# Attention scores from fp32 operands, without the high/low split of u, and a later copy of the attention's sum

### What is the reference?

```python
q, k, v = (proj(Wq), proj(Wk), proj(Wv))
scores = jnp.einsum('bhld,bhmd->bhlm', q, k) * E ** (-0.5)
attn = jax.nn.softmax(scores, axis=-1)
...
attn = jnp.where(causal[None, None], attn, jnp.asarray(NEG_BIAS, attn.dtype))
attn = jax.nn.softmax(attn, axis=-1)
out = jnp.einsum('bhlm,bhmd->bhld', attn, v)
```

### What does the change do?

u is copied by ACT to an fp32 tile and used as it is; the second operand of the scores is the fp32 x (xf_a, now with two buffers) in place of its two fp16 parts. So a step has two fp32 score products in place of four fp16 ones. DVE's subtraction and its semaphore are gone. u now holds the sum twice over, on both halves of the partitions, so g16 is scaled by a half. ACT copies the attention's sum at place 20 of its schedule and not 19. To make room, ysum uses the memory of vt[0].

```diff
-ORD_DVE = "mrNubcCsdBD"
+ORD_DVE = "mrNbcCsdBD"
...
-        xf_a = sb("xf_a", [128, 2 * L])
+        xf_a = [sb(f"xf_a{i}", [128, 2 * L]) for i in range(2)]
...
-        us = [sb(f"us{i}", [128, 2 * L], F16) for i in range(2)]
+        us = [sb(f"us{i}", [128, 2 * L]) for i in range(2)]
...
-        ysum = [sb(f"ysum{i}", [LB, CB, E]) for i in range(2)]
+        ysum = [vt[0][:, i, :].rearrange("p (b e) -> p b e", e=E) for i in range(2)]
...
             def s_step(n, k, q):
                 h, img = k // 2, k % 2
-                pe.wait_ge(u_lo, HEADS * n + h + 1)
+                pe.wait_ge(u_out, HEADS * n + h + 1)
...
                 for b in range(2):
-                    uu = u[:, img * L + LB * b:img * L + LB * b + LB]
-                    mm(ps_s[k % 2][0:LB, L * b:L * b + L], uu, xh_a[q][:, sl], start=True, stop=False)
-                    end = mm(ps_s[k % 2][0:LB, L * b:L * b + L], uu, xl_a[q][:, sl], start=False, stop=True)
+                    end = mm(ps_s[k % 2][0:LB, L * b:L * b + L], u[:, img * L + LB * b:img * L + LB * b + LB], xf_a[q][:, sl], start=True, stop=True)
                 end.then_inc(s_mm, 1)
...
-                copy(g16[:, 4 * g:4 * g + 4, :].rearrange("p h i -> p (h i)"), ps_s[g][:], E ** -0.5).then_inc(g_hi, 1)
+                copy(g16[:, 4 * g:4 * g + 4, :].rearrange("p h i -> p (h i)"), ps_s[g][:], 0.5 * E ** -0.5).then_inc(g_hi, 1)
...
-                copy(us[h % 2][:], ps_u[:, 0:2 * L]).then_inc(u_hi, 1)
+                copy(us[h % 2][:], ps_u[:, 0:2 * L]).then_inc(u_out, 1)
...
-                        first, to = {"e": (0, 15), "x": (1, 16), "u": (-2, 12), "v": (-1, 2), "t": (4, 19), "h": (-12, -12), "H": (19, 19), "N": (LN_AT[0], LN_AT[1])}.get(
+                        first, to = {"e": (0, 15), "x": (1, 16), "u": (-2, 12), "v": (-1, 2), "t": (4, 19), "h": (-12, -12), "H": (20, 20), "N": (LN_AT[0], LN_AT[1])}.get(
...
-            def u_lo_step(n, h):
-                dve.wait_ge(u_hi, HEADS * n + h + 1)
-                u = us[h % 2]
-                dve.tensor_tensor(u[64:128], ps_u[64:128, 0:2 * L], u[64:128], ALU.subtract).then_inc(u_lo, 1)
```

More of the change, by code:

```diff
@@ L235, in vit_tower @@
         a_cen, a_var, a_x = sem("a_cen"), sem("a_var"), sem("a_x")
-        v_mm, v_evac, u_mm, u_hi, u_lo = sem("v_mm"), sem("v_evac"), sem("u_mm"), sem("u_hi"), sem("u_lo")
+        v_mm, v_evac, u_mm, u_out = sem("v_mm"), sem("v_evac"), sem("u_mm"), sem("u_out")
         s_mm, max_done, e1_done, mask_done, r_done = sem("s_mm"), sem("max_done"), sem("e1_done"), sem("mask_done"), sem("r_done")
@@ L735, in u_step @@
                     pe.wait_ge(a_x, n + 1)
-                shared(u_lo, "u")
+                shared(u_out, "u")
                 mm(ps_u[:, 0:2 * L], g16[:, h, :], xh_a[q][:], start=True, stop=False)
@@ L935, in z_slot @@
                 if isinstance(s, int) and s < 2:
-                    pe.wait_ge(u_lo, HEADS * NPAIR)
+                    pe.wait_ge(u_out, HEADS * NPAIR)
                     pe.wait_ge(t_evac, SUB * NPAIR)
@@ L1036, in start_a @@
                         act.wait_ge(a_x, n)
-                    copy(xf_a[:], ps_b[1][:, 0:2 * L]).then_inc(a_cs, 1)
+                    copy(xf_a[q][:], ps_b[1][:, 0:2 * L]).then_inc(a_cs, 1)
                 if step == 1:
@@ L1059, in sum_out, with u_step @@
                 copy(h_b[:], ps_o[:, 0:L]).then_inc(hb_ready, 1)
-            def u_hi_step(n, h):
+            def u_step(n, h):
                 act.wait_ge(u_mm, HEADS * n + h + 1)
-                copy(us[h % 2][:], ps_u[:, 0:2 * L]).then_inc(u_hi, 1)
+                copy(us[h % 2][:], ps_u[:, 0:2 * L]).then_inc(u_out, 1)
             def exp1(n, k):
@@ L1198, in round_ @@
                         elif op == "u" and at % 2 == 0:
-                            u_hi_step(n, (at + 2) // 2)
+                            u_step(n, (at + 2) // 2)
                         elif op == "v":
@@ L1278, in _ @@
                 d = g16[64:128, 4 * g:4 * g + 4, :].rearrange("p h i -> p (h i)")
-                dve.scalar_tensor_tensor(d, ps_s[g][64:128, :], E ** -0.5, d, ALU.mult, ALU.subtract).then_inc(g_lo, 1)
+                dve.scalar_tensor_tensor(d, ps_s[g][64:128, :], 0.5 * E ** -0.5, d, ALU.mult, ALU.subtract).then_inc(g_lo, 1)
             dve.wait_ge(g_hi, 3)
@@ L1363, in start_a @@
                 XS.start(n)
-                normal(XS, ps_b[1], a_cs, a_rb, xf_a, xh_a[q], xl_a[q], n + 1, a_x)
+                normal(XS, ps_b[1], a_cs, a_rb, xf_a[q], xh_a[q], xl_a[q], n + 1, a_x)
             def stage_b(n, j):
@@ L1525, in round_ @@
                     for op in ORD_DVE:
-                        first, to = {"m": (-1, 14), "r": (0, 17), "s": (2, 17), "u": (-2, 12), "N": (LN_AT[2], LN_AT[2])}.get(
+                        first, to = {"m": (-1, 14), "r": (0, 17), "s": (2, 17), "N": (LN_AT[2], LN_AT[2])}.get(
                             op, (B_FROM, B_FROM + len(PARTS_B) - 1) if op in "bcd" else (C_FROM, C_FROM + len(PARTS_C) - 1))
@@ L1537, in round_ @@
                             scale_step(n, at - 2)
-                        elif op == "u" and at % 2 == 0:
-                            u_lo_step(n, (at + 2) // 2)
                         elif op == "N":
```

### Where does the old version spend its time?

The page is one execution under the profiler, slowest core; times in us unless marked ns, Lnnn a source line. Parts: engine busy times, 40 slices in busy tenths (PEclk is TensorE's granted clock), DMA queues, the critical chain, the costliest instruction groups (busy, mean ns, idle before and its releaser), DMA issues.

```text
span 2184.6 us, 54937 instructions
## 1 busy us (share of the span) xinstructions
PE 1833.2 (84%) x15492; PEld 1365.5 (63%) x15492; DVE 1543.3 (71%) x4799; ACT 1458.7 (67%) x5929; POOL 1187.8 (54%) x1995
## 2 busy tenths in 40 slices
PE   2678999998999998999899999999998886888870
PEld 1345666666666666666666666666666566777870
DVE  1366888888888888888788888888888653333224
ACT  0487888888888888888788888888888421111110
POOL 3333555555555555555555555555544366677770
PEclk9698999999999999999999999999999786688785
DMA  7853454544545544555445544444500243655436
GB/s 98 98 64 85 80 88 83 79 78 78 78 83 87 87 79 79 85 98 91 72 82 88 88 79 79 78 78 79 79 35 36 68 126 79 135 127 130 120 92 177
DMA packets 240095, 192.49 MB, mean 88 GB/s; under 512 B 89151, under 2 KB 220368, under 8 KB 239840
## 3 DMA queue, kind: packets, MB, share of 16 engines
q1 hardware_dynamic: 180576, 149.24, 40.2%
q10 hardware_dynamic: 42624, 27.05, 4.6%
q0 software_dynamic: 16640, 13.13, 2.7%
HBM read 170.41 MB, written 21.08 MB: 88 GB/s over the span
## 4 chain that ended last, share of the span: by engine, by line
PE 36%; DVE 21%; ACT 17%; issue 12%; DMA 5%; POOL 3%; ACTq 3%; SPq 2%; POOLq 0%; DVEq 0%
ACT e L1070 6%; ACT p L1080 4%; PE ps_o L773 4%; DVE us L1299 3%; PE ps_t L759 2%; DVE nmax L1303 2%; DVE p L1321 2%; ACT us L1021 2%; PE ps_o L673 2%; ACT pt L1021 2%; PE ps_s L749 2%; PE ps_o L954 2%; DVE hid L1394 2%; DMA wt<-in_E1W 2%; POOL y_scratch L588 2%
## 5 line engine op out<-in xcount | busy, mean ns | idle before, releaser
L529 POOL TENSOR_SCALAR_AFFINE_SELECT e<-e 98x196 f32<-98x196 f32 x512 | 192.4, 376 | 515.2 <-ACT e L1070 509.9
L1070 ACT ACTIVATE e<-ps_s,nmax 98x196 f32<-98x196 f32 x1024 | 444.3, 465 | 34.3 <-DVE nmax L1303 33.5
L1080 ACT ACTIVATE p<-e,rins 98x98 f32<-98x98 f32 (+1 forms) x1024 | 442.9, 467 | 3.2 <-POOL e L529 3.2
L1303 DVE TENSOR_REDUCE nmax<-ps_s 98x2 f32<-98x392 f32 x512 | 287.3, 561 | 169.6 <-PE ps_s L750 165.4
L588 POOL DMA_INDIRECT y_scratch<-yo,dst x264 | 257.9, 977 | 101.5 <-issue 75.4
L537 POOL DMA_INDIRECT rows_scratch<-rows,posi x256 | 257.9, 1007 | 99.0 <-issue 96.1
L1021 ACT ACTIVATE pt<-ps_t 98x294 f32<-98x294 f32 x512 | 235.6, 460 | 96.9 <-PE ps_t L759 95.5
L563 POOL COPY xpx<-xin 112x196 f32<-112x196 f32 x512 | 270.9, 572 | 45.9 <-DMA xin<-in_x 45.9
L749 PE MATMUL ps_s<-xh_a,us 128*98 128x196 f16 x1024 | 232.2, 264 | 60.7 <-DVE us L1299 60.5
L1321 DVE TENSOR_TENSOR p<-p,rins 98x294 f32<-98x294 f32 x512 | 255.7, 499 | 5.9 <-issue 0.2
L1070 ACT ACTIVATION_READ_ACCUMULATOR e<-ps_s,nmax 98x1 f32 x1024 | 255.2, 249 | 0.0
(11 more groups left out here) (281 smaller groups left out, 4769.9 us busy)
## 6 DMA issues: line engine op xcount, KB each, us to landing
gates_b<-gate_scratch SPq DMA_DIRECT2D x128, 392.0 KB
xin<-in_x SPq DMA_DIRECT2D x192, 196.0 KB, 10.1
xin<-in_x SPq DMA_DIRECT2D x192, 189.0 KB, 11.1
wt<-in_E1W ACTq DMA_DIRECT2D x264, 96.0 KB
xr<-rows_scratch SPq DMA_DIRECT2D x264, 33.0 KB
raw<-y_scratch SPq DMA_DIRECT2D x32, 196.0 KB
y_scratch<-yo,dst POOLq DMA_INDIRECT x264
rows_scratch<-rows,posi POOLq DMA_INDIRECT x256
```

Source lines behind the costliest of these rows:

```text
L1070: last = act.activation(e1[k % NA][:, b, :], ps_s[k % 2][0:LB, L * b:L * b + L], ACT.Exp, bias=nmax[k % NA][:, b:b + 1], accum_out=sums[k ...
L1080: last = act.activation(p2[k % NA][:, LB * b:LB * b + LB * (b + 1)], e1[k % NA][:, b, 0:LB * (b + 1)], ACT.Exp, scale=rins[k % NA][:, 0, b ...
L1303: dve.tensor_reduce(nmax[k % NA][:], ps_s[k % 2][0:LB, 0:2 * L].rearrange("p (b m) -> p b m", b=2), AX, ALU.max, negate=True).then_inc(max ...
```

### How long did it take before?

| | before |
|---|---|
| median of 3 runs | 2187.37 us (2183.42 to 2193.09) |
| profiled execution | 2186.4 us, its span 2184.6 us |
| PE matmul busy in the span | 1833.2 us (84%) |
| DVE busy | 1543.3 us (71%) |
| ACT busy | 1458.7 us (67%) |
| POOL busy | 1187.8 us (54%) |
| chain that ended last, by engine | PE 36%, DVE 21%, ACT 17%, issue 12% |

### Did it help?

The kernel now needs 2.8% less time.

| | before | after |
|---|---|---|
| median | 2188.93 us (2183.42 to 2193.09, 4 runs) | 2128.47 us (2119.78 to 2132.49, 4 runs) |
| span of the profiled execution | 2184.6 us | 2130.7 us |
| PE matmul busy | 1833.2 us (84%) | 1872.4 us (88%) |
| DVE busy | 1543.3 us (71%) | 1391.1 us (65%) |
| ACT busy | 1458.7 us (67%) | 1467.1 us (69%) |

The ratio is 0.972, with a 95% interval of 0.9682 to 0.9758: 60.5 us less by the medians.

The account below looks back on a forecast made before the run. No engine was taken to bound alone; the chain of waits hops between in-order PE, DVE and ACT. Per round -2.6 + 3.3 - 1.2 = -0.5 us, over 32 rounds -16 us: 2172 us, between 2105 and 2235.

Parts of the forecast that it names:

- DVE's subtraction: Subtraction for u removed: 4.6 us of DVE a round, ps_u freed, scores earlier; 4.6% of the chain, -2.6 us a round.
- The later copy: ACT's copy of the attention's sum one step later: its 1.82 us wait should vanish, estimated at -1.2 us a round.
- PE's added time: Score products in fp32: 0.33 us more a step, 5.3 us of PE a round; their 3.3 us on the chain doubles.
- the "part": Share of ACT's 1.82 us wait before the sum's copy expected to return elsewhere, so only 1.2 us a round counted.
- The length of a round: One pair of images, 16 steps, in the steady stretch: 56.5 us; 32 rounds make some 1,810 us of the kernel.
- The danger that was named: PE, already the fullest engine, has to be near 93% occupied after the fp32 score products.
- the way to the other side: PE's 5.3 us only partly from idle time, transpositions and scores queue: round +1.5 us, kernel 2235 us; slower 0.32.

### Why was the prediction wrong?

The forecast was 16 us less, to 2172 us, and the measured time was 60.5 us less. The direction was right and the time lies inside the stated range of 2105 to 2235 us, but the size was off by almost a factor of four.

The main cause of the gain is that VectorE's subtraction for u is gone. With the later copy in place and the fp16 products kept, leaving out the subtraction alone took the kernel from 2165.7 to 2102.4 us, 63 us less. The later copy gave 23 us more, and the fp32 products took 26 us back. Each kernel beside the one above it, by the medians, by the ratios to the kernel before (of 2189 us), and by the time from the first copy of the attention's sum to the last in the one trace of each:

| kernel | median | difference | by the ratios | in the trace's rounds |
|---|---|---|---|---|
| before | 2189.1 us | | | |
| copy of the sum one step later | 2165.7 us | -23.4 | -21 | -28.8 |
| and the scores no longer wait for DVE's subtraction, which still runs | 2138.2 us | -27.5 | -33 | -19.7 |
| and the subtraction isn't done | 2102.4 us | -35.7 | -26 | -47.5 |
| and two fp32 products for four fp16 ones (the change) | 2128.5 us | +26.0 | +19 | +39.6 |

The columns agree on every sign and nearly on the total, while a single step is known only to some 10 us either way. Which of the two steps of the subtraction is the larger therefore stays open.

Point by point:

- **PE's added time: the step that failed.** The prediction said that the share of the score products on the chain of waits, 5.9% or 3.3 us a round, doubles with their duration: +106 us. The duration did double, 0.33 to 0.66 us a step. But the kernel with fp32 products took only 26 us more than the one with fp16 products and no subtraction, 0.8 us a round (0.6 to 1.3 by the other two columns). A line's share of the chain says how long the engine was the last one waited for; here the lengthened lines didn't lengthen each such piece by as much, and some of their time went into PE's idle time. In the stretch from 300 to 1600 us PE idled 107.9 us with the fp16 products and 41.5 us with the fp32 ones. With a round of 48.1 and of 49.4 us (the mean distance of the copies h_b in those two traces) these are 4.0 and 1.6 us a round. The 2.4 us that went and the 0.8 us that the round grew don't make up the whole 5.3 us; the rest wasn't traced, and lies within PE's busy time, in which matmuls overlap. That little idle time was left was shown by doing every fp32 product twice: 260.6 us more, 78% of the time added. On the passes themselves the Trainium skill, "FP8 and Floating Point Precision", section "TensorE Precision Notes", says that true FP32 takes four passes through the PE array; the trace agrees, as an fp32 product of 196 columns holds PE 0.33 us and an fp16 one 0.083 us.

- **DVE's subtraction.** Foreseen at 2.6 us a round, 83 us, by its share of the chain; measured 63 us, 2.0 us a round. The mechanism was told as DVE's time, the bank's release and the scores' earlier start. The earlier start is worth 20 to 33 us by the three columns. The rest, 26 to 48 us, is what the running subtraction costs although no product waits for it; in the kernels with fp32 products, putting it back beside them cost 43 us. What the prediction didn't name is what stands behind the subtraction in DVE's order: the row maximum, for which ACT waits, and stage c's low part, for which PE waits. Without it, and with fp16 products, ACT's wait for the maximum fell from 30.6 to 4.6 us in the stretch from 300 to 1600 us, and PE's for the low part from 32.8 to 19.0 us. The bank's release was small: PE waited for it 11.2 us in that stretch with fp16 products, and 0.8 us in the whole execution with fp32 ones. A higher granted clock isn't needed to explain the load's cost: in the fp32 pair it was 1.00 with the subtraction and 0.99 without.

- **The later copy.** Foreseen at 1.2 us a round, 38 us; measured alone, 23.4 us, 0.7 us a round. The wait of 1.8 us was indeed gone, and a wait of 0.7 us a round came back before ACT's next copies (17.1 us in 25 rounds), which is the "part" that the prediction expected to return. That alone would leave 1.1 us; where the remaining 0.4 us (0.2 by the trace's rounds) went is open.

- **The length of a round.** The prediction took 56.5 us as half of the stretch between 1000 and 1113 us. That stretch is a little longer than two rounds (57.1 and 51.4 us, 108.4 together), and it held the one long round of the trace, with a stall of 2.9 us for which the profile shows no releaser:

```profile
1050.98 0.59 PE L759 MATMUL ps_t<-ident,p 98*98 98x98 f32 x3 [2.90 <-issue]
```

  The other rounds are about 51.1 us. The sum didn't rest on the length alone, but the shares of the chain turned into microseconds did: 5.9% of 51.1 us is 3.0 and not 3.3. That makes the missed step some 10 us smaller and doesn't save it.

- **The danger that was named,** a PE so full that each step queues behind it, is near. The prediction said 93% occupied, which its own rows don't give: 49.8 us of PE in a round and 5.3 more are 55.1 of some 56 us, 98%. Measured were 96.8% in the rounds (1258.5 of 1300 us). The round grew by the fp32 products, as the way to the other side said, but by less than its 1.5 us, and the two gains outweighed it. With every product done twice the danger came to pass.

With the two gains as forecast and PE's term as measured, the sum would have been -83 - 38 + 26 = -95 us. All three terms were too large, and the one on the other side by the most.

### What carries over to other kernels?

Where three in-order engines take turns as the last one waited for, as here, the share of the chain that a line holds can be far from the price of lengthening it (3.3 us a round by the share, 0.8 measured): for work that is added, look first at the idle time of that engine in that stretch, and for work that is taken away at what stands behind it in the engine's order. An operation whose result nobody needs can still cost its place in the queue: put back beside the path, the subtraction cost 43 us with fp32 products and about 36 us (26 to 48) with fp16 ones. Take the length of a round from many rounds, not from the first window that is opened.

### What did the runs show of the hardware?

**The granted clock rose with the change.** In the kernel before each round has a short stretch at the lower level, 1.2 GHz. Here are neighbouring stretches of 2.5 us of the kernel before:

```profile
925.00:927.50 2.50, 2.30 (x16) 1.60 (x15) 2.36 (x6) 2.38 (x10) 1.78 (x4) 0.50 0.19 71
927.50:930.00 2.50, 2.50 (x28) 1.96 (x27) 2.40 (x6) 1.48 (x6) 0.71 (x2) 0.85 0.56 224
930.00:932.50 2.50, 2.50 (x24) 1.74 (x22) 2.31 (x7) 2.50 (x12) 1.30 (x2) 1.00 0.84 337
```

PE had idled 1.42 us shortly before, waiting for stage c's low part:

```profile
924.43 0.34 PE L844 MATMUL ps_c<-xh_c,qw 128*128 128x392 f16 x1 [1.42 <-DVE xl_c L1360]
```

In the kernel after, 50 us in the same place are at 2.4 GHz throughout (1.00 for 900 to 950 us), and from 300 to 1600 us only five short stretches fall below. The mean there is 0.95 before, 0.96 with the later copy alone, 0.97 with the subtraction beside the fp16 products, 0.99 without it, and 1.00 with it beside the fp32 ones. The last has PE waits of up to 1.4 us for the same low part and mostly keeps the clock, so such a wait alone isn't what brings the stretch about; PE is also busier there, 1236.5 of 1300 us against 1186.5. What the clock itself gave wasn't measured apart from the rest: among the kernels with fp16 products it rises with each step, so a part of each of their gains may be its own.

**ACT's records overlap by differing amounts, so the sum of their durations isn't the engine's time.** The two exponentials of one step begin 0.40 us apart in these kernels (63 to 66 pairs each between 700 and 900 us: 0.401 before, 0.402 after, 0.402 with the later copy alone), while the record of one and that of its accumulator read add up to 0.71, 0.67 and 0.65 us (means of the profile pages: 465 + 249, 442 + 225 and 432 + 216 ns). Two exponentials in a row, of the kernel before:

```profile
1006.60 0.46 ACT L1070 ACTIVATE e<-ps_s,nmax 98x196 f32<-98x196 f32 x1
1006.91 0.24 ACT L1070 ACTIVATION_READ_ACCUMULATOR e<-ps_s,nmax 98x1 f32 x1
1007.00 0.47 ACT L1070 ACTIVATE e<-ps_s,nmax 98x196 f32<-98x196 f32 x1
```

The mean of one exponential fell from 465 to 442 ns with the change, which looks like a faster ACT; the starts show that it isn't. The Trainium skill, "ScalarE: Activation LUTs", section "What ACT_TABLE_LOAD costs", says that back-to-back ACTIVATEs overlap by about 93 ns; the trace agrees that neighbouring records overlap, but not always by that much: the accumulator read above overlaps the exponential behind it by 0.15 us, and the amount varies from kernel to kernel.
